# Image phase with weights in eight pieces, squares added in three passes and ScalarE normalising; another order in the quantize pass; the weight maximum at the end of the row phase

**Trace summary.** How to read it: one execution, slowest core, us unless ns; L and a number is a source line. 1 busy time by engine, 2 the same in 40 slices (tenths; PEclk the granted TensorE clock), 3 DMA queues, 4 the chain that set the end, 5 groups by cost and what they waited for, 6 DMA issues and landing times. The chain is left out here.

```text
span 2087.9 us, 36227 instructions
## 1 busy us (share of the span) xinstructions
PE 1487.2 (71%) x10613; PEld 1117.9 (54%) x10613; DVE 1466.6 (70%) x3069; ACT 1223.0 (59%) x2959; POOL 449.1 (22%) x1032
## 2 busy tenths in 40 slices
PE   3888468888888862548444444443999977999968
PEld 3888467777777751336311111111555546888857
DVE  3788734555556644557699999998899985888841
ACT  2344223333233313448699999996999974777741
POOL 6001100000000000002133333333566740111100
PEclk9988668888889875999755555555999998999986
DMA  8566410000000002225411111111333334222210
GB/s 175 129 181 167 128 37 1 10 9 0 9 9 9 9 10 61 60 66 202 159 33 32 35 37 32 32 32 42 90 104 100 96 110 158 74 74 74 75 31 3
DMA packets 87300, 140.85 MB, mean 67 GB/s; under 512 B 12352, under 2 KB 69651, under 8 KB 87001
## 3 DMA queue, kind: packets, MB, share of 16 engines
q1 hardware_dynamic: 85104, 137.99, 23.0%
q0 software_dynamic: 1536, 1.90, 0.5%
q10 hardware_dynamic: 608, 0.31, 0.1%
HBM read 94.36 MB, written 45.80 MB: 67 GB/s over the span
## 5 line engine op out<-in xcount | busy, mean ns | idle before, releaser
L1310 PE MATMUL rw_ps<-rw_qk 32*128 32x273 bf16 x768 | 137.9, 404 | 241.0 <-DVE rw_sums L1345 139.1
L1379 ACT ACTIVATE rw_ps<-rw_ps,rw_nb 128x273 f32<-128x273 f32 x608 | 290.6, 523 | 24.6 <-POOL rw_nb L1279 23.3
L1338 DVE TENSOR_REDUCE rw_nm<-rw_ps 128x2 f32<-128x546 f32 x448 | 292.3, 697 | 10.4 <-PE rw_ps L1310 10.2
L1670 ACT ACTIVATE pr_e<-pr_ps 128x819 f32<-128x819 f32 x288 | 234.2, 854 | 32.1 <-PE pr_ps L1614 22.8
L1310 PEld LDWEIGHTS rw_ps<-rw_qk 32*128 32x128 bf16 x768 | 39.5, 99 | 339.3 <-DVE rw_sums L1345 154.2
L1746 DVE TENSOR_SCALAR pr_p<-pr_e 128x822 bf16<-128x822 f32 x288 | 177.5, 661 | 24.1 <-ACT pr_e L1670 12.9
L1379 ACT ACTIVATION_READ_ACCUMULATOR rw_ps<-rw_ps,rw_nb 128x1 f32 x608 | 164.0, 270 | 0.0
L1614 PE MATMUL pr_ps<-pr_q,raw_tiles 128*128 128x273 bf16 x864 | 151.4, 285 | 12.0 <-DMA pr_q<-kept_QK 11.6
L309 PE MATMUL im_psx<-im_weff,im_xt 120*128 120x193 f32 x784 | 143.0, 347 | 6.0 <-DMA im_xt<-in_xcol 4.9
L309 PEld LDWEIGHTS im_psx<-im_weff,im_xt 120*128 120x128 f32 x784 | 141.1, 205 | 6.7 <-DMA im_xt<-in_xcol 5.0
L1279 POOL TENSOR_TENSOR rw_nb<-rw_nm,c_sc 128x2 f32<-128x2 f32 x448 | 86.1, 194 | 270.5 <-DVE rw_nm L1338 263.5
(11 more groups left out here) (370 smaller groups left out, 3674.1 us busy)
## 6 DMA issues: line engine op xcount, KB each, us to landing
im_xt<-in_xcol SPq DMA_DIRECT2D x49, 480.0 KB, 10.5
kept_QK<-qk_qko SPq DMA_DIRECT2D x32, 411.0 KB, 3.0
rw_qk<-kept_QK SPq DMA_DIRECT2D x32, 411.0 KB
raw_tiles<-kept_QK SPq DMA_DIRECT2D x128, 51.4 KB, 1.8
pr_q<-kept_QK SPq DMA_DIRECT2D x32, 205.5 KB, 2.5
qz_yt<-kept_Y SPq DMA_DIRECT2D x32, 204.8 KB
out_hin<-kept_H SPq DMA_DIRECT2D x26, 252.0 KB, 3.2
out<-out_out SPq DMA_DIRECT2D x26, 252.0 KB
```

Source lines behind the costliest of these rows:

```text
L1310: ins = pe.matmul(ps[:, bank + c, 0:N], qk[r, s, 0, g, t * 128:(t + 1) * 128], qk[r, s, 1, g, 0:N], start=True, stop=True)
L1338: v.tensor_reduce(nm[:, s, columns(pair)], ps[:, bank:bank + w, 0:N], AX.X, ALU.max, negate=True).then_inc(maxed, 1)
L1379: ins = act.activation(scores, scores, ACT.Exp, bias=nb[:, s, i:i + 1], scale=alpha, accum_out=zz[s][:, i:i + 1])
L1670: act.activation(e[:, w % 3, :, 0:N], ps[:, 3 * at:3 * at + 3, 0:N], ACT.Exp, scale=alpha).then_inc(exp_done[at], 1)
```

**Starting point.**

| what | value |
| --- | --- |
| median of 3 runs | 2089.46 us (2087.79 to 2090.46) |
| the profiled execution: its time, its span | 2089.68 us, 2087.9 us |
| PE, DVE, ACT, POOL busy | 1487.2, 1466.6, 1223.0, 449.1 us |
| image phase, 0 to 255 us | projections from 50.8 to 231.5 us, last DVE operation at 253.5 us |
| quantize pass | 812 to 930 us, DVE busy 67.7 us of it |
| row phase | 1022 to 1435 us |

**Reference program.**

```python
# image: 5 shifted copies, 16x16 patches, LayerNorm, projection
tokens = _patchify(_shifted_concat(x), 16)          # (32, 196, 3840)
h = jnp.einsum('bnd,de->bne', _layernorm(tokens, gamma, beta), W) + b
h = jnp.concatenate([h, text(x_txt, ...)], axis=1)  # (32, 273, 192)
# attention: every operand is fake-quantized with one scale for the whole tensor
qkv = fake_quant(_layernorm(h)) @ fake_quant(w_qkv) + b_qkv
attn = fake_quant(softmax(fake_quant(q) @ fake_quant(k).T * scale))
out = fake_quant(attn @ fake_quant(v)) @ fake_quant(w_proj) + b_proj
```

**Change tried.** The weights arrive in eight pieces with a semaphore each, behind the bias row, and the folding of piece k waits for piece k alone. The sum of the eight squares becomes three additions of halves. DVE computes -mean x rstd, and ACT normalises in the following step, after its fifth tile's squares; DVE takes the largest value of a step in the next one. The loops over the image steps are written out for all engines. In the quantize pass the next image's rounding comes ahead of both maxima, the next transposes behind both products, and ACT enlarges before it copies back. In the row phase the reduction over partitions moves behind POOL's loop.

```diff
-                sp.dma_start(wsh[:, :, :, :], T["wsh"]).then_inc(w_loaded, 16)
                 sp.dma_start(brow[:, :], ...).then_inc(w_loaded, 16)
+                for k in range(KT):
+                    sp.dma_start(wsh[:, k, :, :], T["wsh"][:, k, :, :]).then_inc(wsh_loaded[k], 16)
...
+                def normalize(it):
+                    act.wait_ge(nmr_done, it + 1)
+                    act.wait_ge(y_stored, it * 16)
+                    for s in range(TILES):
+                        ins = act.activation(y[:, s, :], h[:, s, :], ACT.Identity, scale=hrstd[:, s:s + 1], bias=nmr[:, s:s + 1])
+                    ins.then_inc(y_done, 1)
...
+                        if s == 4 and it > 0:
+                            normalize(it - 1)
...
-                        v.tensor_reduce(sqs[:, s, :], sq[:, s, :, :].rearrange("p k n -> p n k"), AX.X, ALU.add
-                                        ).then_inc(sq_summed, 1)
+                        chain(v.tensor_tensor(sq[:, s, 0:4, :], sq[:, s, 0:4, :], sq[:, s, 4:8, :], ALU.add))
+                        chain(v.tensor_tensor(sq[:, s, 0:2, :], sq[:, s, 0:2, :], sq[:, s, 2:4, :], ALU.add))
+                        v.tensor_tensor(sqs[:, s, :], sq[:, s, 0, :], sq[:, s, 1, :], ALU.add).then_inc(sq_summed, 1)
+                    if it > 0:
+                        largest(it - 1)
...
-                    for s in range(TILES):
-                        ins = v.tensor_scalar(y[:, s, :], h[:, s, :], mv[:, s, 0:1], hrstd[:, s:s + 1],
-                                              ALU.subtract, ALU.mult)
+                    v.scalar_tensor_tensor(out=nmr[:, :], in0=mv[:, :, 0], scalar=-1.0, in1=hrstd[:, :],
+                                           op0=ALU.mult, op1=ALU.mult).then_inc(nmr_done, 1)
...
                 for b in range(B):            # quantize pass, ACT
-                    take(b)
                     if b + 2 < B:
                         enlarge(b + 2)
+                    take(b)
...
                 for b in range(B):            # quantize pass, DVE
-                    maxima(b, 0)
                     if b + 2 < B:
                         quantize(b + 2)
+                    maxima(b, 0)
                     maxima(b, 1)
...
                 for b in range(B):            # quantize pass, PE
                     products(b, 0)
+                    products(b, 1)
                     if b + 2 < B:
                         turn(b + 2)
-                    products(b, 1)
...
-                pool.wait_ge(weights_maxed, 1)
-                pool.partition_all_reduce(C["gwmax"][:, :], C["wmax"][:, :], 128, RMAX)
                 pool.wait_ge(mask_set, 2)
                 with pool.Fori(0, B // 2) as it:
...
+                pool.wait_ge(weights_maxed, 1)
+                pool.partition_all_reduce(C["gwmax"][:, :], C["wmax"][:, :], 128, RMAX)
```

More of the change, by code:

```diff
@@ L179, in image_phase @@
         psb = m.ps("psb", [128, 2, 256])
+        nmr = m.sb("nmr", [128, TILES])
         w_loaded = m.sem("w_loaded")
+        wsh_loaded = [m.sem(f"wsh_loaded{k}") for k in range(KT)]
+        nmr_done = m.sem("nmr_done")
         x_loaded = [m.sem(f"x_loaded{s}") for s in range(TILES)]
@@ L229, in _ @@
                 load(0)
-                with sp.Fori(0, STEPS - 1) as it:
+                for it in range(STEPS - 1):
                     load(it + 1)
@@ L244, in _ @@
                                             ).then_inc(gathered, 16)
-                with pool.Fori(0, STEPS) as it:
+                for it in range(STEPS):
                     pool.wait_ge(var_done, it + 1)
@@ L256, in _, with take @@
                 act.preload_act_table(ACT.Square)
-                act.wait_ge(w_loaded, 96)
+                act.wait_ge(w_loaded, 80)
                 r5, r4, r1 = (float(np.sqrt(k / FEAT)) for k in (5.0, 4.0, 1.0))
[L259 to L266, removed]
+                def take(it, s):
+                    act.wait_ge(projected, it * TILES + (s + 1))
+                    if s == 0:
+                        act.wait_ge(u_used, it)
+                    act.activation(u[:, s, :], psx[s][:, 0:D + 2], ACT.Copy).then_inc(taken[s], 1)
+                def normalize(it):
[4 more added lines that the diff above has]
+                    ins.then_inc(y_done, 1)
+                for it in range(STEPS):
                     for s in range(TILES):
@@ L277, in _ @@
                         act.activation(sq[:, s, 7, :], xt[:, s, 7, :], ACT.Square, scale=r1).then_inc(squared, 1)
+                        if s == 4 and it > 0:
+                            normalize(it - 1)
                         if s >= LAG:
-                            take(s - LAG)
+                            take(it, s - LAG)
                     for s in range(TILES - LAG, TILES):
-                        take(s)
+                        take(it, s)
+                normalize(STEPS - 1)
             @block.tensor
@@ L285, in _ @@
                 pe.wait_ge(ones_set, 1)
-                pe.wait_ge(w_loaded, 96)
+                pe.wait_ge(w_loaded, 80)
                 for k in range(KT):
+                    pe.wait_ge(wsh_loaded[k], 16)
                     for s in range(5):
@@ L297, in _ @@
                 pe.wait_ge(bias_set, 2)
-                with pe.Fori(0, STEPS) as it:
+                for it in range(STEPS):
                     def mean_square(s):
@@ L317, in _ @@
                 chain = Chain(v, vchain)
-                v.wait_ge(w_loaded, 96)
+                v.wait_ge(w_loaded, 80)
                 chain(v.tensor_copy(weff[:, :, D:D + 1], cntw[:, :].unsqueeze(2)))
                 for k in range(KT):
+                    v.wait_ge(wsh_loaded[k], 16)
                     ins = v.tensor_scalar(weff[:, k, 0:D], wsh[:, k, 0, :], gsh[:, k, 0:1], None, ALU.mult)
@@ L332, in _, with largest @@
                 v.wait_ge(bias_set, 2)
-                with v.Fori(0, STEPS) as it:
-                    chain.loop(it, 6)
+                def largest(it):
+                    v.wait_ge(y_done, it + 1)
+                    chain(v.tensor_reduce(ymx[:, :], y[:, :, :].rearrange("p s d -> p (s d)"), AX.X, ALU.max,
+                                          apply_absolute_value=True))
+                    chain(v.tensor_tensor(C["ymax_img"][:, :], C["ymax_img"][:, :], ymx[:, :], ALU.max))
+                for it in range(STEPS):
                     for s in range(TILES):
                         v.wait_ge(squared, it * TILES + (s + 1))
-                        v.tensor_reduce(sqs[:, s, :], sq[:, s, :, :].rearrange("p k n -> p n k"), AX.X, ALU.add
-                                        ).then_inc(sq_summed, 1)
+                        chain(v.tensor_tensor(sq[:, s, 0:4, :], sq[:, s, 0:4, :], sq[:, s, 4:8, :], ALU.add))
[3 more added lines that the diff above has]
+                        largest(it - 1)
                     for s in range(TILES):
@@ L367, in _ @@
                     v.wait_ge(hrstd_done, it + 1)
-                    v.wait_ge(y_stored, it * 16)
-                    for s in range(TILES):
-                        ins = v.tensor_scalar(y[:, s, :], h[:, s, :], mv[:, s, 0:1], hrstd[:, s:s + 1],
-                                              ALU.subtract, ALU.mult)
[L372 to L376, removed]
+                    v.scalar_tensor_tensor(out=nmr[:, :], in0=mv[:, :, 0], scalar=-1.0, in1=hrstd[:, :],
+                                           op0=ALU.mult, op1=ALU.mult).then_inc(nmr_done, 1)
+                largest(STEPS - 1)
 def text_phase(nc, T, C):
```

**Estimate beforehand.** Barriers separate the changed stretches, so gains add; PE and pixel waits were to set image steps, about DVE's work the quantize rounds. 13 + 12 + 30 + 4 = 59 us gained, so about 2030 us, 80% range 2012 to 2052.

**After the run.** New time over old: 0.966, so faster.

The changed kernel took 2019.68 us (median of 4 runs, 2018.03 to 2020.63), 0.966 of the kernel before, 95% interval 0.9643 to 0.9676. The profiled execution took 2020.63 us, its span is 2018.5 us.

The account below looks back on a forecast made before the run.

Parts of the forecast that it names:

- Quantize pass, forecast about 30 us: Quantize pass: the new order takes the transposes out of the closed loop; 32 rounds give about 30 us.
- the new length of a round: Quantize pass: 2.3 to 2.5 us a round, where rounding started every 3.45 us and DVE needs 2.2 us.
- Image start, forecast 13 us: Image start: folding in pieces hides behind the weight load, projection begins near 35 us, not 50.85; 13 us counted, not 16.
- still arrive slower than PE consumes them: Image start: pixel tiles arrive slower than PE uses them once projection begins early, so 13 us gained, not 16.
- Image steps, forecast 12 us: Image steps: DVE falls from 28 to some 23 us, PE and pixel waits set 25.5 to 26 us; 12 us gained.
- 2 us in each of five or six steps: Image steps: a step takes 25.5 to 26 us where DVE's 28 us set it, saving 2 us in five or six.
- the shorter tail: Image steps: a shorter tail, counted with the savings per step in the 12 us, without a size of its own.
- the cheaper sum of squares: Image steps, DVE: three additions cost near 1.4 us a tile, against 1.90 us for the strided sum.
- an assumed 0.1 us fixed for each addition: Image steps: 896 elements priced by the 955 ns of 768, plus about 0.1 us fixed per addition, near 1.4 us.
- Row phase, forecast 4 us: Row phase: moving the reduction returns 10 us at the start, part goes back at the end; 4 us gained.
- The prediction's strongest way to a slower kernel: Pixel and y transfers bind image and quantize, the reduction's gaps land at the row phase's end: 2096 us; slower 0.03.

**Why the prediction was right, and where its sizes missed.**

The forecast was about 2030 us, within 2012 to 2052; the kernel took 2019.68. The main cause of the gain is the quantize pass's new order: with its old order alone put back the kernel took 2062.26 us, 42.6 us more, and in the traces the pass took 107.7 us with the old order and 72.7 us with the new.

- **Quantize pass, forecast about 30 us, measured 40.8.** The mechanism was right: before, rounding, transposes, products and maxima form a ring, in which each waits for the one ahead of it, and the new order takes the transposes out of it. The term that missed is the new length of a round: 2.3 to 2.5 us were forecast, where VectorE's own operations make 2.2 us; against the 3.45 us that a round took on average before, that gives 30 to 37 us, and the forecast took the low end. The new round is 2.06 us: VectorE runs without a gap, and consecutive operations overlap by some hundredths of a microsecond, so even the sum of durations was too long. Against 3.28 us before, 31 intervals give 38 us. The rest lies at the pass's start, where TensorE's granted clock was at half speed. There the ring took 4.65 us a round, for five rounds of the profiled execution before: a matmul of the products took 435 ns in place of 280, one of the transposes 284 in place of 216. VectorE's order matters most: alone it gave rounds of 2.30 us, a pass of 76.9 us and 2020.31 us; TensorE's order alone gave 2.81 us, 98.7 us and 2045.67 us, one run each. ScalarE's order alone was not tried.
- **Image start, forecast 13 us, measured 16.0.** That folding hides behind a load in pieces was right: with one transfer again the kernel took 2035.65 us, 16.0 us more, and projection began at 50.83 us in place of 34.85. The step that failed is that the pixel tiles would "still arrive slower than PE consumes them": the first step's projections took 18.65 us, as before, without a wait. The squares of its seven tiles, which follow the load, begin (46.30 - 31.43) / 6 = 2.5 us apart, in the kernel before (53.15 - 34.06) / 6 = 3.2 us, while the projection of a tile takes 18.65 / 7 = 2.7 us; so the pixels, already ahead at the start, stayed ahead. The 16.0 us are the most that any trace shows: in the five others whose weights come in pieces, projection began at 35.60 to 37.04 us, a gain of 13.8 to 15.3 us, so the forecast's size was low by 1 to 3 us.
- **Image steps, forecast 12 us, measured 10.3.** That VectorE set the steps before, and that TensorE and the pixel load set them after, was right: the spacing of the first projections went from 26.8 us on average (28.0 from the fourth step on) to 25.6, TensorE's wait for VectorE's sums from 25.0 us in all to none, and TensorE now waits 3.3 to 3.7 us for pixels ahead of each step. The term that missed is 2 us in each of five or six steps: 28 us a step held from the fourth step on only, so from the first step's first projection to the seventh's the steps gave 160.6 - 153.6 = 7.0 us, and the shorter tail behind that the other 3.2. The forecast also counted the cheaper sum of squares as part of what brings this. It is cheaper, 1.40 us against 1.90 us as forecast, and it brings nothing here: with the strided sum back the kernel took 2018.65 us, the same. That its price came out is in part luck: 1.24 ns an element and an assumed 0.1 us fixed for each addition went into it, and by the three measured additions it is (687 - 292) / (512 - 128) = 1.03 ns and some 0.16 us (292 - 128 x 1.03), two misses that cancel. With the loops written out, moving the normalising to ScalarE and the largest value behind the next sums is enough to bring VectorE below the other limit. Which of these would do alone, and what writing out the loops adds, was not tried.
- **Row phase, forecast 4 us, measured 4.0 in the stretch.** The first bias came 9.7 us sooner, relative to the phase's start, and most of that went back at the barrier behind the phase, which now waits for the reduction. With the reduction ahead of the loop again the stretch took 432.5 us, as before, against 428.1 to 429.1 in the six traces with the late one. The whole kernel's times (2023.53 us in that form) are too wide apart to show 4 us.
- The rest of the kernel took 2.8 us longer in the changed trace, 632.6 to 635.4 us; it took 635.5 us with the early reduction too, so this isn't the late reduction's doing. With the quantize pass's old order put back alone it took 632.8 us, as before, though nothing behind that pass was changed there, so executions differ by as much. The cause stays open.

The prediction's strongest way to a slower kernel was that the transfers of pixels and of y, not the engines' order, bind image and quantize. It holds in part, and for the image steps alone, where TensorE waits for pixels once VectorE is out of the way; in the quantize pass the same transfers served rounds of 2.06 us.

The Trainium skill's page "VectorE: DVE Perf Modes", in its section on the TRN2 errata, gives (N + 151) / 0.96 ns for an f32 addition of two tensors of N elements a partition, exact at 512 and 2048. The traces agree within 1%, at 512 and at the smaller sizes of 256 and 128 too: 691, 424 and 291 ns by it, 687, 425 and 292 measured.

**What to carry to other kernels.**

In a software pipeline over several in-order engines, write down one round as it runs and look for the ring: an engine that waits for another's work on the item that it has itself just prepared. Put what starts the next item first on the engine that is to be the limit, and forecast that engine's plain busy time as the new round. A cheaper instruction on an engine that falls off the critical path by another change buys only more waiting, so test each of two reliefs alone. A load whose consumer works piece by piece is best cut into pieces, each with a semaphore of its own.

**What was not expected of the hardware.**

The quantize pass began in every kernel here with TensorE's granted clock at half speed (in the changed kernel after TensorE had stood idle for 38.3 us), and how long it stayed there differed widely. The windows of the kernel before (stretch: us, busy time of PE, PEld, DVE, ACT, POOL, then granted clock, DMA share, GB/s):

```profile
820.00:830.00 10.00, 6.43 (x34) 3.67 (x35) 4.78 (x8) 3.26 (x6) 0.00 (x0) 0.50 0.26 75
830.00:840.00 10.00, 7.06 (x39) 4.06 (x40) 4.20 (x6) 3.25 (x6) 0.00 (x0) 0.50 0.15 44
840.00:850.00 10.00, 6.03 (x43) 3.73 (x42) 5.87 (x9) 4.87 (x9) 0.00 (x0) 0.86 0.14 43
850.00:860.00 10.00, 5.44 (x48) 3.69 (x48) 6.37 (x11) 4.90 (x9) 0.00 (x0) 1.00 0.23 63
```

and of the changed kernel:

```profile
788.52:800.00 11.48, 8.44 (x53) 5.73 (x54) 5.50 (x10) 7.24 (x14) 0.00 (x0) 0.55 0.39 110
800.00:830.00 30.00, 24.57 (x235) 19.16 (x234) 29.31 (x44) 27.44 (x46) 0.00 (x0) 1.00 0.36 99
```

Before, the clock stayed at 1.2 GHz for some 28 us of the pass, with TensorE busy 6.4 to 7.1 us of 10, and rose to 2.4 GHz at about 843 us, when a round went from 4.65 to 3.28 us. In the changed kernel it was up before 800 us, with TensorE busy 8.44 of the first 11.48 us of the pass. With TensorE's new order alone it stayed down for 31 us, with TensorE busy 26.05 us of them, as the stretches of that kernel show:

```profile
789.00:820.00 31.00, 26.05 (x134) 14.88 (x134) 15.67 (x24) 15.50 (x29) 0.00 (x0) 0.50 0.24 68
820.00:850.00 30.00, 19.44 (x173) 13.25 (x173) 21.38 (x33) 16.88 (x32) 0.00 (x0) 0.99 0.28 75
```

With the quantize pass's old order put back in the changed kernel, the profiled execution ran only one round of 4.65 us, where the kernel before had five. So the same order can meet a short or a long slow stretch; what decides that, no run here tells. That execution took 2054.19 us, the other three of that kernel 2060.97 to 2064.30; whether those met a longer slow stretch, no trace shows.

The reduction of the weights' maxima over the partitions shows as 0.38 us of GpSimd, but ahead of it stands a gap of 5.8 to 7.0 us in the eight traces, at the loop's end too, where its input had long been there (6.21 us in the changed kernel), and behind it one of 7.0 to 8.8 us before the next ordinary operation, in either place. The Trainium skill's "GPSIMD Engine Reference", section "Instruction dispatch", puts the first call of a freshly loaded kernel at about 6 us with no instruction in the profile. The gaps of 5.8 to 7.0 us ahead of the reduction agree with that size; but it is the third such reduction of the program, so no trace here shows that it is such a first call.
